# A recommendation tower's pair interactions: the order of batch units written out, the dense pieces and row sums placed anew

## The diff under test

The formula for the order of units is replaced by strings written out for each stage (`ORDER`): stage 2 has four batch units instead of two, stage 3 two instead of four, the others as many as before but in other places. The stages are now: i; iff; ibbbb; ibffffb; ibffbfbbf; ifbbfbffffb; iffbbffffbfbf; ibfbbfffbfbfffb. The last batch unit is unit 63, the chunk's last. VectorE takes two row sums in a chunk instead of four (those of units 45 and 57), so ScalarE takes 22 instead of 20. The network's pieces are at units 10, 26, 47, 61 instead of 10, 20, 30, 40. Reductions come four units behind instead of three, and quads are transposed two units ahead of their stage instead of four.

```diff
-BATCH_PAIRS = [0, 0, 1, 2, 2, 2, 2, 3]
+
+ORDER = ["", "ff", "bbbb", "bffffb", "bffbfbbf", "fbbfbffffb", "ffbbffffbfbf", "bfbbfffbfbfffb"]
...
-        couples = [(x, m) for x in range(0, k - 1, 2) for m in range(2)][:BATCH_PAIRS[k]]
+        couples = [(x, m) for x in range(0, k - 1, 2) for m in range(2)][:ORDER[k].count("b") // CT]
         firsts = [own[1 + m * k + x] for x, m in couples]
-        batch = [("batch", n, t) for n in firsts for t in range(CT)]
-        fields = [("fields", n, 0) for n in own[1:] if n not in firsts and n - 1 not in firsts]
-
-        count = len(batch) + len(fields)
-        places = [x * count // len(batch) for x in range(len(batch))]
-        units += [batch.pop(0) if x in places else fields.pop(0) for x in range(count)]
+        batch = iter([("batch", n, t) for n in firsts for t in range(CT)])
+        fields = iter([("fields", n, 0) for n in own[1:] if n not in firsts and n - 1 not in firsts])
+        units += [next(batch) if x == "b" else next(fields) for x in ORDER[k]]
...
-SUM_UNITS = [10, 20, 30, 40]
+SUM_UNITS = [45, 57]
...
-REDUCE_LAG = 3
+REDUCE_LAG = 4
...
-    return max(first - 4, q * NU + FIRST_OF[k - 1] + 1) if k else max(first - 4, 0)
+    return max(first - 2, q * NU + FIRST_OF[k - 1] + 1) if k else max(first - 2, 0)
...
-PIECE_UNITS = [10, 20, 30, 40]
+PIECE_UNITS = [10, 26, 47, 61]
```

## The computation

```python
p = emb_inputs[:, ROW_IDX]
q = emb_inputs[:, COL_IDX]
z = jnp.einsum('bne,hne,bnh->bn', p, kernel, q)      # (1024, 496)
h = jnp.concatenate([z, dense_ctx], axis=1)
h = jnp.maximum(h @ W_top1 + b_top1, 0.0)            # 512
h = jnp.maximum(h @ W_top2 + b_top2, 0.0)            # 256
y = h @ W_top3                                       # (1024, 1)
```

## Where the time went without the edit

| | us |
|---|---|
| three runs | 454.54, 456.80, 457.21 |
| median | 456.8 |
| the profiled execution | 454.52 |
| its span, first to last instruction | 452.7 |
| TensorE / VectorE / ScalarE / GpSimd busy | 396.2 / 347.8 / 323.2 / 242.5 |
| mean granted TensorE clock | 0.981 |

### Its profile

The page is one execution under the profiler, slowest core; times in us unless marked ns, Lnnn a source line. Parts: engine busy times, 40 slices in busy tenths (PEclk is TensorE's granted clock), DMA queues, the critical chain, the costliest instruction groups (busy, mean ns, idle before and its releaser), DMA issues.

```text
span 452.7 us, 9545 instructions
## 1 busy us (share of the span) xinstructions
PE 396.2 (88%) x2912; PEld 222.8 (49%) x2912; DVE 347.8 (77%) x381; ACT 323.2 (71%) x2594; POOL 242.5 (54%) x260
## 2 busy tenths in 40 slices
PE   0224799999979999999989999999969999999957
PEld 0113344545545564655545555555545556555536
DVE  1123599999985798799987789799969789899901
ACT  1000479987993799667994799658986798768961
POOL 5777777777777777777777777777400000000000
PEclk9999899999998999999989999999999999999988
DMA  5776981111111111111111111111000000000000
GB/s 124 166 162 155 225 221 29 28 26 28 28 27 28 30 27 28 27 28 29 28 30 29 28 27 29 26 28 29 18 1 3 0 2 2 1 2 1 1 1 0
DMA packets 13635, 19.28 MB, mean 43 GB/s; under 512 B 5584, under 2 KB 6928, under 8 KB 13584
## 3 DMA queue, kind: packets, MB, share of 16 engines
q1 hardware_dynamic: 5392, 10.27, 9.5%
q0 software_dynamic: 8192, 8.40, 8.3%
HBM read 18.65 MB, written 0.00 MB: 41 GB/s over the span
## 4 chain that ended last, share of the span: by engine, by line
PE 57%; ACT 21%; DVE 7%; POOL 7%; issue 6%; DMA 2%; DVEq 0%
ACT rows_prod L367 20%; PE bil L554 20%; PE bil L539 13%; PE z_ps L574 11%; POOL gathered L347 7%; PE side_ps L599 5%; DVE rows_prod L440 2%; PE side_ps L604 2%; DVE prod L449 2%; PE bil L522 1%; DMA gathered<-in_tbl,ids_sb 1%; PE z_ps L589 1%; PE bil L635 1%; PE bil L659 1%; DVE prod L456 1%
## 5 line engine op out<-in xcount | busy, mean ns | idle before, releaser
L367 ACT ACTIVATE rows_prod<-rows_prod 128x64 f32<-128x64 f32 x1280 | 305.9, 242 | 99.3 <-DVE rows_prod L440 99.0
L347 POOL DMA_INDIRECT gathered<-in_tbl,ids_sb x256 | 242.3, 947 | 80.4 <-issue 77.5
L367 ACT ACTIVATION_READ_ACCUMULATOR rows_prod<-rows_prod 128x1 f32 x1280 | 240.9, 188 | 0.0
L554 PE MATMUL bil<-emb,k_sb 64*128 64x256 f32 x1280 | 172.3, 398 | 8.7 <-DVE emb L428 6.9
L449 DVE TENSOR_TENSOR prod<-bil,emb 128x1024 f32<-128x1024 f32 x128 | 153.9, 1215 | 17.7 <-PE bil L554 17.5
L554 PEld LDWEIGHTS bil<-emb,k_sb 64*128 64x128 f32 x1280 | 121.7, 194 | 81.0 <-issue 42.1
L440 DVE TENSOR_TENSOR rows_prod<-bil,gathered 128x1024 f32<-128x1024 f32 x96 | 116.3, 1215 | 18.6 <-PE bil L539 18.6
L539 PE MATMUL bil<-k_sb,emb 64*128 64x512 f32 x384 | 102.8, 617 | 0.9 <-DVE rows_prod L440 0.8
L574 PE MATMUL z_ps<-prod,sel_sb 128*32 128x512 f32 x576 | 85.2, 605 | 0.0
L539 PEld LDWEIGHTS bil<-k_sb,emb 64*128 64x128 f32 x384 | 33.1, 186 | 32.5 <-issue 14.1
L428 DVE COPY emb<-bil 128x512 f32<-128x512 f32 x32 | 21.8, 680 | 34.3 <-PE bil L522 34.3
(11 more groups left out here) (31 smaller groups left out, 83.7 us busy)
## 6 DMA issues: line engine op xcount, KB each, us to landing
k_sb<-in_k_blocks SPq DMA_DIRECT2D x24, 256.0 KB, 4.9
gathered<-in_tbl,ids_sb POOLq DMA_INDIRECT x256, 2.4
k_sb<-in_k_blocks SPq DMA_DIRECT2D x8, 192.0 KB, 6.1
inner<-in_dense_rows SPq DMA_DIRECT2D x64, 1.0 KB
w_sb<-in_w SPq DMA_DIRECT2D x1, 1024.0 KB
k_sb<-in_k_blocks SPq DMA_DIRECT2D x8, 64.0 KB, 4.6
w_sb<-in_w SPq DMA_DIRECT2D x1, 512.0 KB
ids_sb<-in_ids SPq DMA_DIRECT2D x1, 128.0 KB, 2.1
```

Of the source, the lines that this page charges most:

```text
L347: pool.indirect_dma_start(gathered[:, q % 2, t, field * EMBED:(field + 1) * EMBED], None, tables[field], bass.IndirectOffsetOnAxis(ap=ids_ ...
L367: last = act.activation(row, row, ACT.Copy, accum_out=z_rows[:, t, half, col:col + 1])
L554: last = pe.matmul(out[:, s, i * CHUNK:(i + 1) * CHUNK], k_sb[rows, n, :], e[rows, j, :], start=True, stop=True)
```

## A guess before measuring

Bound differs by stretch: VectorE in chunk 0, TensorE when steady, ScalarE's backlog before turns. Terms -5.2 -5.2 -2.8 -0.4 -2.7 = -16.3 take the span from 452.7 to 436.4, 440.5 us on the runs' scale; range 434 to 449.

## Measured

Faster: a run takes 4.4% less time than it did.

The changed kernel takes 435.52 us (435.10 to 435.74, four runs), the kernel before beside it 455.67; the ratio is 0.9558 (95% interval 0.9515 to 0.9600). The forecast was 440.5, with a range of 434 to 449. The profiled execution took 435.10 us with a span of 433.3, against a span of 452.7 before: 19.4 us less, where the sum said 16.3.

What follows compares the result with a forecast made beforehand.

Steps and rivals of the forecast that it cites:

- Chunk 0: Start to first turn: ScalarE starts sums near 46.2 us and sets the end; turn at 131.3 instead of 136.54, -5.2.
- ScalarE's bound of 131.1: In the first chunk ScalarE, with 22 sums from 46.2 us and one copy of 0.6, ends at 131.1.
- The periods: Turn to turn, steady chunks: 97.0 us each, from 95.1 of TensorE work plus 1.8; -5.2 for chunks 1 and 2 together.
- mutual loss: Time VectorE and TensorE lose to each other over three banks: 2.6 us per steady chunk, of which 0.8 was taken off.
- cost elsewhere: 0: Transposes two units ahead, outside chunk 0: the copy stands behind a multiply TensorE waits for anyway; 0 to 0.7 us per quad, taken as 0.
- the queue: Theory that the gain comes from ScalarE reaching each turn in time, and in chunk 0 from its early start.
- Last chunk: Wait of 4.11 us for ScalarE's sum goes, new first-layer wait of 1.3: net -2.8, and -0.4 of VectorE-TensorE loss.
- Clock and tail: Behind the last turn: without the 4.1 us of idleness TensorE keeps its full clock, so the tail is 2.7 us shorter.
- A (clock): Rival: clock stays low in the tail, or falls at each chunk's 2 us wait; 443.2, up to 446.6 us; chance 0.2.
- B (the wait moves): Rival: small gain, as unit 59's sum is late or VectorE bounds the last stage; 449 to 452 us; chance 0.14.
- C, the four row buffers: Rival: ScalarE is the bound through the row buffers, +3.2 us in each of three chunks; near 467 us; chance 0.06.
- D: Rival: the change does nothing, as VectorE-TensorE loss grows by what the turns give back; 453 to 460 us; chance 0.06.

Runs made afterwards that it cites:

- both proposals: Changed kernel with the second quad of chunks 1 to 3 transposed two units sooner, 434.76 us; the same with the last batch unit at 62, 434.48 us.

## Review

### Why the prediction was right

**Chunk 0 (-5.2, measured -5.7).** Right by its steps: first sum at 45.80 (said 46.2), last multiply starting at 124.39 (said to end near 124.3, 1.3 too early), turn at 130.83 without a wait. ScalarE's bound of 131.1 was right within 0.3, with some luck: its last sum ended 0.4 us ahead of the turn, which TensorE reached by its own work and VectorE's (125.6 + 5.5 gives 131.1 as well). That row buffers would bind at units 28 and 30, and that TensorE would wait for `copy_z` at 58, was wrong: neither waited. Row buffers are close to binding, though: VectorE waited 1.4 to 3.6 us for them in chunk 0 of six of the other kernels.

**The periods (97.0, measured 96.85, 96.84).** The size is right, the working behind it isn't, so that the size is partly luck. I took 0.8 off the mutual loss for spread pieces and a lighter VectorE, and nothing for the lag and the transposes outside chunk 0. The runs give, as what undoing each costs in a full period: pieces 1.5, order 1.1, lag 2.0, transposes 4.2, sums 4.8 (1.3 of it the turn's wait). These can't be added, as they come to 13.6 where 2.8 was gained; each part is worth what it is only beside the others. The step that failed is "cost elsewhere: 0" for the transposes and for `REDUCE_LAG`: I asked only whether anything waits for the moved work, and not what step of VectorE its length now falls into. Neither theory of mine was enough alone: the queue explains the turn's waits, the alignment of VectorE's longer steps (copies, sums, inner units) with reductions and pieces most of the rest. There is a third part, which the prediction counted only in the tail and behind the first turn: stretches at 1.2 GHz inside the periods. The first full period before had two of them.

**Last chunk (-3.2, measured -3.6).** The wait for ScalarE's sums went, and a new one came at the first layer, 0.93 us for 1.3, for the reason given.

**Clock and tail (-2.7, measured -2.9).** The tail is 12.8 us. The granted clock stayed at 2.4 GHz behind the last turn (1.00 from 420.55 to the end). In these runs the tail hangs on the wait ahead of it: with 4.1 to 5.4 us of waiting it took 15.7 (before), 15.8 (order alone, transposes alone) and 16.7 us (sums and pieces undone); with 0.7 or none it took 12.7 to 12.8 (changed kernel, transposes, pieces, lag or order undone, sums and pieces alone, sums at 47 and 61, both proposals). In the four long ones the granted clock was 0.52 to 0.59 from the turn to the end of the first layer. With VectorE's four sums back, the wait of 4.76 us stood ahead of the first layer instead, the slow stretch too, and the tail took 12.8. The advice of the Trainium skill (TensorE: Matmul & The Clock Gate, Part 1), not to fit a sum to the count of slow matmuls, would have dropped this term; in these profiles the term was as good as the others. The runs agree with it for the shorter stretches ahead of the turns: with the sums at 47 and 61 the same kernel showed mean clocks of 0.987 and of 1.000, 5 us apart.

**Where the remaining 5 us of the 440.5 lie.** 1.7 were set aside for a slow stretch that didn't come, 1.4 are the small differences above, and 1.9 come from the scale: I added the 2.3 us by which the runs of before stood above their profiled execution, but the changed kernel's median is 0.4 above its own.

**Signs.** ScalarE's idleness for rows was to be under 45 us and is 58.8 (99.0 before), 42.0 of it ahead of the first sum. The second to fourth turns came at 227.68, 324.52 and 420.55, each a little ahead of the stretch forecast for it. The other signs came as said.

**Rivals.** A (clock) and B (the wait moves) didn't come about; A's mechanism shows in the kernels with the sums at 47 and 61 and with the new transposes alone, where the clock falls ahead of the turns. C, the four row buffers, doesn't decide at this order; with the old order VectorE's waits for them come to 3.6 us, where chunk 0 is 6.3 longer. D's mechanism, mutual loss growing, is what the kernels with old transposes, old lag and old pieces show.

What stays open: I read the costs of copies and reductions from the steps of VectorE, and no run has a copy or a reduction taken away by itself. What the slow stretches cost was not measured apart from the waits that stand ahead of them, and so it isn't shown how much of the 5.5 us of the order alone is theirs.

### What to carry to other kernels

When two engines work through a ring of few buffers at nearly equal load, place one engine's extras so that they share a step with the other's: a 0.6 us copy in one step with a 1.0 us reduction cost once, two units apart it cost 0.5 us more, and the waits listed for TensorE showed 2.6 of 4.2 us in one kernel and 0.2 of 2.0 in another. Read such a pair by the distance between the starts of the slower one's main instruction. Parts of a schedule tuned together can't be priced one by one: the transposes were worth 18 us in the new schedule and nothing in the old one, and removing 8 us of visible waits alone won nothing. Look at the granted clock ahead of each such reading: a loss of 2 us a period that looked like one of alignment was mostly a stretch at 1.2 GHz.

### What was not expected of the hardware

The same wait can be followed by the lower clock or not. In one execution of the kernel before, TensorE waited 2.02 us for the second quad's copy ahead of each of three turns; the clock fell to 1.2 GHz behind the one at 232.61 and stayed at 2.4 GHz behind those at 131.35 and 332.23. With the sums at 47 and 61 it fell behind 1.71 us, three times, and in the changed kernel it never fell behind 1.50 or 1.54. Of four runs of the kernel with the sums at 47 and 61, one had a mean clock of 1.000 and took 4.3 us less than the median.
